# Decomposed relative positions: token order, copies and stores of the row terms, and a contraction of 128 rows

**Profiler page.** The page is one execution under the profiler, slowest core; times in us unless marked ns, Lnnn a source line. Parts: engine busy times, 40 slices in busy tenths (PEclk is TensorE's granted clock), DMA queues, the critical chain, the costliest instruction groups (busy, mean ns, idle before and its releaser), DMA issues.

```text
span 326.0 us, 4274 instructions; the slowest of 8 cores (321.2 to 326.0 us)
## 1 busy us (share of the span) xinstructions
PE 306.0 (94%) x1621; PEld 162.6 (50%) x1621; DVE 158.6 (49%) x262; ACT 233.5 (72%) x269; POOL 40.6 (12%) x46
## 2 busy tenths in 40 slices
PE   8899999999999999999989898599999999999990
PEld 8669986343433443333347898333443433344330
DVE  2886734413393445451477964440624444644052
ACT  1366644899689999999427754379999998999920
POOL 6653103031030000000003410300000000000000
PEclk9969755999999999999999955599999999999997
DMA  6326686597293959610000678564959595950003
GB/s 175 81 54 102 171 141 105 184 168 137 50 131 65 141 84 130 85 15 0 2 1 15 104 200 144 87 195 76 124 91 131 83 131 77 142 88 0 2 0 105
DMA packets 14267, 31.10 MB, mean 95 GB/s; under 512 B 3320, under 2 KB 5176, under 8 KB 14240
## 3 DMA queue, kind: packets, MB, share of 16 engines
q1 hardware_dynamic: 12416, 24.68, 48.9%
q0 software_dynamic: 1712, 6.01, 5.8%
q10 hardware_dynamic: 112, 0.07, 0.1%
HBM read 7.94 MB, written 6.03 MB: 43 GB/s over the span
## 4 chain that ended last, share of the span: by engine, by line
PE 85%; DVE 7%; DMA 3%; ACT 2%; issue 1%; SPq 1%; DVEq 0%; ACTq 0%
PE scores L609 34%; PE acc L620 29%; PE scores L597 5%; PE scores L555 5%; PE acc L565 3%; DMA q<-split 3%; PE scores L521 2%; PE acc L597 2%; PE scores L636 2%; DVE q L866 2%; ACT probs_ring L774 1%; PE acc L1020 1%; DVE x L976 1%; PE acc L346 1%; DVE q L855 1%
## 5 line engine op out<-in xcount | busy, mean ns | idle before, releaser
L774 ACT ACTIVATE probs_ring<-scores 128x1024 f32<-128x1024 f32 x192 | 185.9, 1022 | 31.9 <-PE scores L609 31.9
L609 PE MATMUL scores<-q,k 128*128 128x512 f32 x384 | 117.5, 430 | 5.6 <-DMA q<-split 5.1
L609 PEld LDWEIGHTS scores<-q,k 128*128 128x128 f32 x384 | 66.8, 193 | 93.3 <-issue 40.6
L620 PE MATMUL acc<-probs_ring,v 128*32 128x512 f32 x768 | 103.6, 611 | 1.3 <-ACT probs_ring L774 1.3
L894 DVE CAST q<-q 112x2048 fp32r<-112x2048 f32 x36 | 43.9, 1275 | 36.5 <-DMA q<-split 13.8
L899 DVE STREAM_TRANSPOSE turned<-acc 128x512 f32<-128x512 f32 x12 | 8.6, 716 | 88.7 <-PE acc L620 88.7
L620 PEld LDWEIGHTS acc<-probs_ring,v 128*32 128x32 f32 x768 | 15.2, 108 | 37.8 <-issue 32.3
L555 PE MATMUL scores<-q,split 96*128 96x512 f32 x72 | 22.2, 461 | 1.9 <-DVE q L866 0.8
L499 POOL CAST q_parts<-q_parts 32x1024 fp32r<-32x1024 f32 x12 | 12.4, 1033 | 91.5 <-ACT q_parts L736 90.7
L597 PE MATMUL scores<-q_parts,tables 96*128 96x192 f32 x96 | 20.0, 379 | 0.9 <-issue 0.9
L597 PEld LDWEIGHTS scores<-q_parts,tables 96*128 96x128 f32 x96 | 19.2, 279 | 1.0 <-issue 1.0
(11 more groups left out here) (84 smaller groups left out, 155.3 us busy)
## 6 DMA issues: line engine op xcount, KB each, us to landing
q<-split SPq DMA_DIRECT2D x24, 256.0 KB, 5.5
scratch_h<-q POOLq DMA_DIRECT2D x8, 640.0 KB, 6.8
q<-scratch_h SPq DMA_DIRECT2D x80, 64.0 KB
k<-late SPq DMA_DIRECT2D x36, 128.0 KB, 7.8
q<-q_parts SPq DMA_DIRECT2D x12, 256.0 KB, 7.0
q<-q_parts SPq DMA_DIRECT2D x12, 128.0 KB, 7.4
q<-q SPq DMA_DIRECT2D x16, 64.0 KB
x<-in_x SPq DMA_DIRECT2D x4, 192.0 KB, 5.0
```

Of the source, the lines that this page charges most:

```text
L609: product = nc.tensor.matmul(dst[:, half(n)], t.k[p % 2][:, e, bass.ts(KEY_TILES[s], 128)], t.q[p % 2][:, KEY_TILES[s] % VARIANTS, e, half ...
L620: last = nc.tensor.matmul(t.acc[p % 2][VW * m:VW * (m + 1), :], t.v[:, p, KEY_TILES[s], HD * e:HD * e + VW], probs[:, e, half(n)], start=( ...
L774: nc.scalar.activation(t.probs[n % P_RING][:, e, :], score_buffer(t, m)[:], ACT.Exp, bias=-SHIFT).then_inc(S.exp_done, 1)
```

**Timings so far.**

- time, median of 3 runs: 327.38 us (327.11 to 327.51)
- the profiled execution's own time: 327.77 us
- its span, slowest core: 326.0 us
- spans of the eight cores: 321.2 to 326.0 us
- TensorE busy: 306.0 us (94%)
- ScalarE busy: 233.5 us (72%)
- VectorE busy: 158.6 us (49%)
- mean granted clock of TensorE, slowest core: 0.911

**Task.**

```python
def layer(x, ...):                       # 32 x 32 tokens, 192 channels, 12 heads of 16
    q, k, v = split(groupnorm(x) @ qkv_w + qkv_b)      # the second layer adds low-rank adapters
    attn = einsum('bqc,bkc->bqk', q * 16**-0.5, k)
    rel_h = einsum('bhwc,hkc->bhwk', q, Rh)            # Rh[i, k] = rel_pos_h[i - k + 31]
    rel_w = einsum('bhwc,wkc->bhwk', q, Rw)
    attn = softmax(attn + rel_h[:, :, :, :, None] + rel_w[:, :, :, None, :])
    return x + (attn @ v) @ proj_w + proj_b
```

**Change tried.**

- Tokens are laid out by half of the rows first, then by half of the columns, and `q_parts`, `q`, `w_parts` and `h_parts` follow. A variant of h then is a block of partitions, and goes to the operand in one copy a part of the first pair and in one copy of both parts of the others.
- The rows of w and of q go in two copies, one for each half of the tokens, where one was.
- The four variants of the first pair's h are issued ahead of its w. Both stores of h wait until the first pair's rows are in; before, the first of them started once the h products were written.
- The tables' products contract over 128 partitions instead of 96; the last 32 of `q_parts` and of the tables are zero, and ScalarE writes those of `q_parts` at the start. The table of h has no copies by variant any more.
- The projection bias is folded for each layer in that layer; before, both were folded in the first.

```diff
-HSPAN = SPAN - (VARIANTS - 1) * KROWS
-TABLE_H = HSPAN * 2 * VARIANTS
-TABLE_W = SPAN * 2
-TABLE = TABLE_H + TABLE_W
-
-
-KEY_TILES = [VARIANTS * g + v for v in range(VARIANTS) for g in range(COLBLOCKS)]
+TABLE = SPAN * 2
+W_COLUMNS = 4 * SPAN + 4
+
+
+KEY_TILES = [4 * (v // 2) + 2 * g + v % 2 for v in range(VARIANTS) for g in range(COLBLOCKS)]
...
 def rows_loads(p):
 
-    return 4 * (p // 2 + 1)
+    return 8 * (p // 2 + 1)
 
 
 def keys_loads(p):
@@ -97,7 +94,7 @@
 
 def h_loads(p):
 
-    return 2 * ((p + 1) // 2)
+    return p // 2 + (1 if p % 2 else 2)
 
 
 def output_rows(p, n):
...
-        self.table_rows = sb("table_rows", [QROWS, TABLE])
+        self.table_rows = sb("table_rows", [QROWS, 2, TABLE])
         self.averages = sb("averages", [CH, 2, CH])
         self.ident = sb("ident", [128, 128])
-        self.tables = sb("tables", [QROWS, 1 + 2 * TABLE], F32R)
+        self.tables = sb("tables", [128, W_COLUMNS + 4 * SPAN], F32R)
...
-        self.q_parts = sb("q_parts", [QROWS, PAIRS, N], F32R)
-        self.q = [sb(f"q{i}", [128, VARIANTS, 2, N], F32R) for i in range(2)]
+        self.q_parts = sb("q_parts", [128, NHALF, PAIRS, BANK], F32R)
+        self.q = [sb(f"q{i}", [128, VARIANTS, NHALF, 2, BANK], F32R) for i in range(2)]
...
-    eng.tensor_copy(own_tables(t), t.table_rows[:]).then_inc(W.table_hi, 1)
+    for is_w in range(2):
+        eng.tensor_copy(own_table(t, is_w, slice(0, QROWS)), table_source(t, is_w, slice(0, QROWS))).then_inc(W.table_hi, 1)
 
 
 def split_tables(eng, t, W):
 
-    eng.wait_ge(W.table_hi, 1)
-    low = own_tables(t)[QPART:2 * QPART]
-    eng.tensor_tensor(low, t.table_rows[QPART:2 * QPART], low.bitcast(F32), ALU.subtract).then_inc(W.table_set, 1)
-    eng.wait_ge(W.table_set, 1)
-
-
-def own_tables(t):
-
-    return t.tables[:, 1:].rearrange("p (n b) -> p n b", b=2)[:, :, 0]
+    eng.wait_ge(W.table_hi, 2)
+    rows = slice(QPART, 2 * QPART)
+    for is_w in range(2):
+        low = own_table(t, is_w, rows)
+        eng.tensor_tensor(low, table_source(t, is_w, rows), low.bitcast(F32), ALU.subtract).then_inc(W.table_set, 1)
+    eng.wait_ge(W.table_set, 2)
+
+
+def own_table(t, is_w, rows):
+
+    if is_w:
+        return t.tables[rows, W_COLUMNS:W_COLUMNS + 4 * SPAN].rearrange("p (n b) -> p n b", b=2)[:, :, 0]
+    return t.tables[rows, 2:2 + 4 * SPAN].rearrange("p (n s) -> p n s", s=4)[:, :, 0:2]
+
+
+def table_source(t, is_w, rows):
+
+    own = t.table_rows[rows, is_w, :]
+    return own if is_w else own.rearrange("p (n e) -> p n e", e=2)
 
 
 def table_window(t, is_w, line, b):
 
 
-    first = 1 - b + 2 * ((TABLE_H if is_w else 0) + (SIDE - 1 - line) * (2 if is_w else 2 * VARIANTS))
+    first = (W_COLUMNS - b if is_w else 2 - 2 * b) + 4 * (SIDE - 1 - line)
     return t.tables[:, first:first + 128]
...
-def place_first_h(eng, t, S, part):
-
-
-    rows = t.q[0][MAIN + KROWS * part:MAIN + KROWS * (part + 1)].rearrange("p v e n -> p (v e) n").bitcast(F32)
-    for b in range(2):
-        for g in range(COLBLOCKS):
-            eng.dma_start(rows[:, :, bass.ts(2 * g + b, GRID // 2)], t.h_parts[part][b::2, 0, bass.ts(g, GRID // 2)].bitcast(F32)
-                          ).then_inc(S.h_first, 16)
+def place_first_h(eng, t, S, v, part):
+
+    eng.dma_start(t.q[0][MAIN + KROWS * part:MAIN + KROWS * (part + 1), v].rearrange("r h e n -> r (h e n)").bitcast(F32),
+                  t.h_parts[part][QPART * v:QPART * (v + 1), 0].bitcast(F32)).then_inc(S.h_rows[0][v], 16)
 
 
 def sync_layer(nc, sp, t, S, G, scratch, exact):
 
 
     def place_q(p, i):
-        sp.dma_start(t.q[i][0:W_HI, 0].bitcast(F32), t.q_parts[0:2 * QPART, p, :].bitcast(F32)).then_inc(S.rows[i], 16)
-        sp.dma_start(t.q[i][Q_LAST:MAIN, 0].bitcast(F32), t.q_parts[2 * QPART:QROWS, p, :].bitcast(F32)).then_inc(S.rows[i], 16)
+        for n in range(NHALF):
+            sp.dma_start(t.q[i][0:W_HI, 0, n].bitcast(F32), t.q_parts[0:2 * QPART, n, p, :].bitcast(F32)).then_inc(S.rows[i], 16)
+            sp.dma_start(t.q[i][Q_LAST:MAIN, 0, n].bitcast(F32), t.q_parts[2 * QPART:QROWS, n, p, :].bitcast(F32)).then_inc(S.rows[i], 16)
 
     def place_k(p, i):
         slot, first = (0, QPART * p) if p < 2 else (1, QPART * (p - 2))
@@ -446,41 +452,45 @@
 
     def place_h(p, i):
         for v in range(VARIANTS):
-            for part in range(2):
-                source = scratch["h"][part, :, p - 1].rearrange("(r v e) n -> v r e n", v=VARIANTS, e=2)[v]
-                sp.dma_start(t.q[i][MAIN + KROWS * part:MAIN + KROWS * (part + 1), v].bitcast(F32), source).then_inc(S.h_rows[i][v], 16)
-
-    def place_w(p, i):
-        sp.dma_start(t.q[i][W_HI:W_LO, 0].bitcast(F32), t.w_parts[0][:, p].bitcast(F32)).then_inc(S.rows[i], 16)
-        if p < 2:
-            sp.wait_ge(S.rel_lo, REL_UNITS)
-        sp.dma_start(t.q[i][W_LO:Q_LAST, 0].bitcast(F32), t.w_parts[1][:, p].bitcast(F32)).then_inc(S.rows[i], 16)
-
-
-    for p in range(2):
-        sp.wait_ge(S.qk_lo, p + 1)
-        sp.wait_ge(S.q_again, p + 1)
-        place_q(p, p)
-    sp.wait_ge(G.k_fixed, 4)
+            source = scratch["h"][:, p - 1, QPART * v:QPART * (v + 1)].rearrange("k (r m) n -> k r (m n)", r=KROWS)
+            sp.dma_start(t.q[i][MAIN:128, v].rearrange("r h e n -> r (h e n)").bitcast(F32), source).then_inc(S.h_rows[i][v], 16)
+
+    def place_w(p, i, part):
+        first = (W_HI, W_LO)[part]
+        for n in range(NHALF):
+            sp.dma_start(t.q[i][first:first + SIDE, 0, n].rearrange("r e (g n) -> r (e g) n", g=COLBLOCKS).bitcast(F32),
+                         t.w_parts[part][:, n, p].bitcast(F32)).then_inc(S.rows[i], 16)
+
+    sp.wait_ge(S.qk_lo, 1)
+    sp.wait_ge(S.q_again, 1)
+    place_q(0, 0)
+    sp.wait_ge(G.k_fixed, 4 * NHALF)
     sp.wait_ge(S.qk_lo, Q_SPLITS + 1)
     place_k(0, 0)
+    for v in range(4):
+        sp.wait_ge(S.rel_hi, TABLE_UNITS)
+        place_first_h(sp, t, S, v, 0)
+        sp.wait_ge(S.rel_lo, TABLE_UNITS)
+        place_first_h(sp, t, S, v, 1)
+    sp.wait_ge(S.rel_hi, REL_UNITS)
+    place_w(0, 0, 0)
+    sp.wait_ge(S.rel_lo, REL_UNITS)
+    place_w(0, 0, 1)
+    for part in range(2):
+        place_w(1, 1, part)
+    sp.wait_ge(S.q_again, 2)
+    place_q(1, 1)
     place_k(1, 1)
-    sp.wait_ge(S.rel_hi, TABLE_UNITS)
-    place_first_h(sp, t, S, 0)
-    sp.wait_ge(S.rel_lo, TABLE_UNITS)
-    place_first_h(sp, t, S, 1)
-    sp.wait_ge(S.rel_hi, REL_UNITS)
-    place_w(0, 0)
-    sp.wait_ge(S.rows[0], 16 * rows_loads(0))
-    place_w(1, 1)
-    sp.wait_ge(S.h_first, 16 * 8)
-    sp.wait_ge(S.h_stored, 64)
+    for v in range(VARIANTS):
+        sp.wait_ge(S.h_rows[0][v], 16 * h_loads(0))
+    sp.wait_ge(S.h_stored, 16 * 2)
     place_h(1, 1)
 
     for p in range(PAIRS):
...
-            place_w(p + 1, (p + 1) % 2)
+            for part in range(2):
+                place_w(p + 1, (p + 1) % 2, part)
             place_q(p + 1, (p + 1) % 2)
...
 def store_layer(nc, pool, t, S, scratch):
 
     for part in range(2):
         if part == 0:
-            pool.wait_ge(S.rel_hi, TABLE_UNITS)
-        else:
             pool.wait_ge(S.rows[0], 16 * rows_loads(0))
-        for b in range(2):
-            dst = scratch["h"][part].rearrange("k u (g b n) -> k (u g) b n", g=COLBLOCKS, b=2)[:, :, b]
-            src = t.h_parts[part][b::2, 1:PAIRS].rearrange("p u (g n) -> p (u g) n", g=COLBLOCKS)
-            pool.dma_start(dst, src.bitcast(F32)).then_inc(S.h_stored, 16)
+            for v in range(VARIANTS):
+                pool.wait_ge(S.h_rows[0][v], 16 * h_loads(0))
+        dst = scratch["h"][part].rearrange("u k n -> k u n")
+        pool.dma_start(dst, t.h_parts[part][:, 1:PAIRS].bitcast(F32)).then_inc(S.h_stored, 16)
...
+    grid = t.q_parts[:].rearrange("p h u (g a b i l) -> p h u g a b i l", g=COLBLOCKS, a=HBLOCKS // NHALF, b=WBLOCKS, i=BLOCK)
+    pe.wait_ge(W.table_set, 2)
+    pe.wait_ge(G.padded, PAIRS)
...
-                    queries = grid[:, :, b, :, first, :, i]
+                    queries = grid[:, :, :, b, :, first, :, i].rearrange("p h u a i -> p (h u) a i")
                     dst = bank[:, bass.ts(i, LINE)]
                 else:
                     line = SIDE // 2 * b + LINES * first + i
-                    queries = grid[:, :, :, HBLOCKS // 2 * b + first, :, i, :].rearrange("p u g b l -> p (u g) b l")
+                    queries = grid[:, b, :, :, first, :, i, :].rearrange("p u g b l -> p (u g) b l")
...
-                                    t.q[p % 2][:, KEY_TILES[s] % VARIANTS, e, half(n)], start=True, stop=stop)
+                                    t.q[p % 2][:, s // COLBLOCKS, n, e, :], start=True, stop=stop)
...
-def fold_products(nc, pe, t, G):
+def fold_products(nc, pe, t, G, layer):
 
 
     pe.wait_ge(G.late_loaded, LATE_LOADS)
-    for layer in range(LAYERS):
-        for oc in range(NC2):
-            at = NC2 * layer + oc
-            for c in range(NC2):
-                rows = slice(0, LAST_ROWS) if c else slice(0, 128)
```

(97 more changed lines are left out.)

2 lines of the change are left out of this document (removed).

**Forecast.** The prediction took the stage before each layer's first scores, ending in the wait for w rows, as the limit acted on; 3 + 2.5 + 1 - 2 = 4.5 us off 327.4 gave 322.9, stated as 322.5 us, range 317 to 328.

**Effect.** New time over old: 1.0398, so slower.

The change made the kernel slower: 340.15 us (338.86 to 342.80, 4 runs) against 327.44 us, a ratio of 1.0398 with an interval of 1.0362 to 1.0434. The prediction was 322.5 us, in a range of 317 to 328. The profiled execution took 342.80 us, the longest of the four.

The account below looks back on a forecast made before the run.

Parts of the forecast that it names:

- The first scores of each layer: Between projections and first scores: w rows no longer behind stores, fold halved; gains about 3 us second layer, 2 to 3 first.
- the limit: Second layer's first scores: last w rows at about 204 us, TensorE itself allowing them only at about 205 us, lower clock.
- The chance that 128 rows keep it: Table products: 128 rows may hold the clock up through them; chance one in three, adding about 1 us in all.
- the 2 us a layer: First scores of each layer: gain of about 2 us a layer if the clock held through the table products.
- the rows that the forecast used: First layer's timeline before the change: first eight score products took 3.75 us, four later ones 1.20 us.
- The stores: After first scores: 2.5 MB of stores begin only there, so second pair's h loads follow 13 to 16 us after.
- a stall of 0 to 3 us a layer, say 1 us: Second pair's scores, due at about 16 us after the first scores, wait for h loads following the held stores.
- a gain of 6.5 us: Whole kernel before stalls: 3 us second layer, 2.5 us first layer, 1 us for the clock.
- the way to the other side that was named: Second pair: stores take 18 us or more, it waits 4 us or more a layer, clock falls; about 330 us.

**Why the prediction was wrong.**

The main cause of the measured 12.7 us is how the loads of h were cut, which cost 9.2 to 9.6 us; the held stores cost another 4.8 to 5.3 us, and the rest of the change gains 1.8 us. After the change one copy brings a variant's rows of both parts from HBM, and its source has an outermost dimension of 2. In the tail of a pair's loads, with nothing else moving, the DMA share was 0.13 of 16 engines (2 of 16 are 0.125), at 53 GB/s, and a pair's 512 KB took 10.6 us. Cut in two by part, with an outermost dimension of 8, the share was 0.50 and the kernel took 331.00 us in place of 340.15 us. With the same four copies a pair and a tensor laid out so that the outermost dimension is 16, the share was 1.17, the loads took 5.4 us and the kernel 329.19 us. With only the first store released early it took 335.31 us. With the loads cut in two and the first store released early it took 325.68 us, less than the 327.4 us before the change, and no core waited for the loads of h.

The Trainium skill states the rule, in "DMA: Bandwidth & Descriptors", section "Why a DMA increments its semaphore by 16 and not by 1": the generator of descriptors "looks at each access pattern's slowest non-size-1 dim, as the instruction carries it, and picks the largest k ≤ 16 that divides both of those dim sizes", k being the number of engines. By that rule the trace agrees: 2 against 16 gave 0.13, 8 against 8 gave 0.50, 16 against 16 gave over 1.0.

**The first scores of each layer: the time was right, the limit was not.** The forecast was that they come about 3 us sooner in the second layer and 2 to 3 us in the first, since the w copies no longer stand behind the stores. Counted from the first table product, they come 2.7 us and 2.1 us sooner. But in the second layer the rows of w were forecast at 19.7 us after that product and TensorE to be the limit, at 20.7 us; TensorE was ready at 16.7 us, at the higher clock, and idled 4.1 us for rows that came at 20.8 us. How much of it is the stores can be read with the loads cut in two: releasing the first store early brings the first scores 3.2 us later in the first layer and 0.6 us in the second. So the reason holds for the first layer; of the 2.7 us of the second most came from something else, which was not isolated.

**The clock: up in the products, down again at the scores.** The chance that 128 rows keep it was put at one in three. In the second half of the second layer's table products (198.9 to 204.8 us) it was 1.00, where 0.50 was granted before (187 to 197 us), and the 24 value products that follow took 2.84 us in place of 5.31 us. In the first layer it was 1.00 from 30.5 to 46.6 us, where it was 0.74 (30 to 42.4 us) and 0.50 (42.4 to 47.5 us) before. But TensorE then idled about 4 us for the rows of w, and at the first scores of the second layer the clock was 0.54 again, the lower level of 1.2 GHz with little of 2.4; those eight products took 3.75 us as before. So the 2 us a layer did not come. By the rows that the forecast used they would have been 1.35 us for these eight products (3.75 against twice 1.20). That the 128 rows hold the clock was not tested by a run of its own; the moved fold and the new layout came with them.

**The stores: the time was right.** The forecast put the start of the second pair's loads at 13 to 16 us after the first scores, with 2.5 MB of stores ahead of them in place of half. It was 15.8 and 15.7 us. The second pair was due later than the 16 us of the forecast, 17.4 and 18.0 us after the first scores.

**The step that failed: "a stall of 0 to 3 us a layer, say 1 us".** It priced only when the loads of h start. For how long they last it had no term, though the diff made each a single copy of both parts. The second pair's first scores came 6.7 us and 7.8 us after the first load was issued; with an outermost dimension of 16 it was 3.4 us and 3.7 us. So the stall was 5.1 us and 5.5 us. With the 3.4 and 3.7 us it would have been 1.8 and 1.4 us, an estimate from the starts and due times above, and within the forecast. Behind the stall stood a restart at the lower clock: the first two steps of the pair took 3.84 us and 2.5 to 2.8 us, where a step takes 2.12 us, 4.5 us more in both layers. And 4.7 us of small waits came at later pairs, for which the forecast had no term. Their loads have a whole pair's time of 17 us, but w, q, k and h of a pair, issued in a row and with slow loads of h at their end, took 18.7 us for the fourth pair of the first layer, from the first issue at 92.84 us to the end of the traffic at 111.5 us. Stalls, restarts and small waits make 19.8 us, about the 19.3 us that were lost behind the first scores.

**The sum.** The forecast was a gain of 6.5 us less 2 us of stall, 4.5 us in all. What was got in the profiled execution is 4.8 us ahead of the first scores, and a loss of 19.3 us behind them. Of the way to the other side that was named, two parts happened: the second pair waited 4 us or more in each layer, and the clock fell in that gap. The reason given for them, stores that take 18 us or more, did not: the loads started at 15.8 us. Its time, 330 us, was too low by 10 us, since it had the stores as the only cause. With the stores held and an outermost dimension of 16 it would have been close: that kernel took 329.19 us.

**The hold by itself.** In the kernel after, with the loads cut in two, the held first store costs 5.3 us: released early, the kernel went from 331.00 to 325.68 us and the waits at the second pair, which all eight cores had, were gone. In the kernel before, holding the first store and nothing else gave 330.64 us, a ratio of 1.0088 (1.0057 to 1.0120), but in another way. It brought the second layer's first scores forward by 1.4 us, and the loads of the second pair's h started 12.6 us after them in place of 8.8 us, which was still in time: no core waited at its second pair. The slowest core waited 1.6 us and 5.2 us at the third and fourth pairs, five cores not at all, and the median of the cores' spans stayed at 324 us. Why single cores are hit there is open.

**What to carry to other kernels.**

When copies are merged, look at the outermost dimension that the copy has on either side, after dimensions with matching strides are merged, before the number of copies or packet length: 2, 8 and 16 here meant shares of 0.13, 0.50 and 1.17, and making one copy out of two was free in one layout of the tensor and cost over 9 us in another. Read the DMA digits for a low share while somebody waits; here it was a copy on few engines and no shortage of bandwidth. And when a transfer is moved off one deadline, count to its next one: the stores here have to be in, and loaded again, by the second pair, 17 to 18 us later. When the metric is the slowest core, look at the other cores too before a difference is put down to a wait: a time in the forecast range came about here by another wait than the one that was forecast.

**What was not expected of the hardware.**

- Four times the engines gave little more rate: 53 GB/s at a share of 0.13, 66 to 74 GB/s at 0.5 (8 partitions written a copy), and 131 GB/s at 1.17 (16 partitions). Worked out from these, an engine moved some 26 GB/s where two ran, and 8 to 9 GB/s where eight or sixteen did. The kernel still gained 9.2 us from the step to 0.5. Whether it is the partitions written, the source, or that a copy then gives each engine one row of 8 KB in place of eight, was not tried.
- In the second layer the granted clock fell inside the table products after the change too (0.50 from 195 to 197 us, after a wait of 1.05 us ahead of them), but with 128 rows it came back to 1.00 while they ran; before, with 96 rows, it stayed at 0.50 from 187 us to the scores. That the rows did it was not tried alone.
- The same 2.5 MB of held stores were in, and the second pair's loads issued, 12.4 and 12.6 us after the first scores in the layout before, and 15.8 and 15.7 us after them in the new one, where the second pair's copies of q and k run beside them too. Which of the two did it was not tried.
